# Reordering GpSimd's gathers and scatters in the expert phase: by units, eight units ahead, sixteen row buffers

## What was changed

GpSimd gathers eight units before the first scatter, into sixteen row buffers. Then, unit by unit, it writes the unit's two scatters, each behind its own wait, and gathers the unit eight further on. The `ys` buffers, eight as before, rotate by unit (four units deep) with semaphores by unit. `spot_hot`, which lay behind the twelve row buffers, has memory of its own.

```diff
-            NX = 12
+            NX, AHEAD = 16, 8
             free_w = attn_w[:].rearrange("p m s k n -> p (m s k n)")
-            spot_hot = free_w[:, NX * 2 * D:NX * 2 * D + SB * P].rearrange("p (s n) -> p s n", n=P)
+            spot_hot = sb("spot_hot", [P, SB, P], F16, part)
             xg = [free_w[:, i * 2 * D:(i + 1) * 2 * D] for i in range(NX)]
...
-            ys = [[[sb(f"ys{i}_{t}_{q}", [P, D], F32, part) for q in range(2)] for t in range(2)] for i in range(2)]
+            ys = [[sb(f"ys{i}_{q}", [P, D], F32, part) for q in range(2)] for i in range(4)]
...
-            landed = [[sem(f"landed{i}_{q}") for q in range(2)] for i in range(2)]
+            landed = [[sem(f"landed{i}_{q}") for q in range(2)] for i in range(4)]
...
-                for i in range(2):
+                for i in range(4):
                     for q in range(2):
-                        sp.wait_ge(landed[i][q], 32 * (E // 4))
+                        sp.wait_ge(landed[i][q], 16 * (UNITS // 4))
...
-                for u in range(6):
+                for u in range(AHEAD):
                     for q in range(2):
                         gather(u, q)
                 pool.wait_ge(rows_zero, 16 * TOPK * B)
-                for pair in range(E // 2):
+
+                for u in range(UNITS):
                     for q in range(2):
-                        pool.wait_ge((y_act, y_dve)[q], 2 * pair + 2)
-                        for t in range(2):
-                            add_rows(2 * pair + t, q)
-                        u = 2 * pair + 6 + q
-                        if u < UNITS:
-                            for qq in range(2):
-                                gather(u, qq)
+                        pool.wait_ge((y_act, y_dve)[q], u + 1)
+                        add_rows(u, q)
+                    if u + AHEAD < UNITS:
+                        for q in range(2):
+                            gather(u + AHEAD, q)
...
                         act.wait_ge(y_done, u + 1)
-                        if pair >= 2:
-                            act.wait_ge(landed[pair % 2][0], 32 * (pair // 2))
+                        if u >= 4:
+                            act.wait_ge(landed[u % 4][0], 16 * (u // 4))
                         n = column(u, 0)
-                        nc.scalar.activation(ys[pair % 2][t][0][:], bank[BY[0]][:], ACT.Copy,
+                        nc.scalar.activation(ys[u % 4][0][:], bank[BY[0]][:], ACT.Copy,
                                              scale=w_slot[:, n:n + 1]).then_inc(y_act, 1)
...
                         dve.wait_ge(y_done, u + 1)
-                        if pair >= 2:
-                            dve.wait_ge(landed[pair % 2][1], 32 * (pair // 2))
+                        if u >= 4:
+                            dve.wait_ge(landed[u % 4][1], 16 * (u // 4))
```

More of the change, by code:

```diff
@@ L1553, in add_rows @@
                 def add_rows(u, q):
-                    pair, t = unit(u)
                     n = column(u, q)
@@ L1557, in add_rows @@
                                          out_offset=bass.IndirectOffsetOnAxis(ap=dst_row[:, n:n + 1], axis=0),
-                                         in_=ys[pair % 2][t][q][:], in_offset=None)\
-                        .then_inc(landed[pair % 2][q], 16)
-                for u in range(6):
+                                         in_=ys[u % 4][q][:], in_offset=None)\
+                        .then_inc(landed[u % 4][q], 16)
+                for u in range(AHEAD):
                     for q in range(2):
@@ L1721, in _ @@
                         dve.wait_ge(y_done, u + 1)
-                        if pair >= 2:
-                            dve.wait_ge(landed[pair % 2][1], 32 * (pair // 2))
+                        if u >= 4:
+                            dve.wait_ge(landed[u % 4][1], 16 * (u // 4))
                         n = column(u, 1)
-                        v.tensor_scalar(ys[pair % 2][t][1][:], bank[BY[1]][:], w_slot[:, n:n + 1], None, ALU.mult)\
+                        v.tensor_scalar(ys[u % 4][1][:], bank[BY[1]][:], w_slot[:, n:n + 1], None, ALU.mult)\
                             .then_inc(y_dve, 1)
```

## The computation

```python
logits = x @ gate_w.T
probs = jax.nn.softmax(logits, axis=-1)
rw, sel = jax.lax.top_k(probs, TOP_K)
rw = rw / rw.sum(axis=-1, keepdims=True)
...
def per_expert(e, we1, we2, we3):
    mask = sel.T == e
    ...
    buf = jnp.zeros(cap + 1, jnp.int32).at[slot_idx].set(ar_flat)
    flat = buf[:cap]
    valid = ar_cap < fm.sum()
    tok = flat % T
    slot = flat // T
    xs = x[tok]
    h = jax.nn.silu(xs @ we1.T * (xs @ we3.T)) @ we2.T
    w = jnp.where(valid, rw[tok, slot], 0.0)
    return (tok, h * w[:, None])
toks, contribs = jax.vmap(per_expert)(jnp.arange(E), w1, w2, w3)
out = jnp.zeros((T, H), x.dtype).at[toks.ravel()].add(contribs.reshape(-1, H))
```

## Where the time went without the edit

| | before |
|---|---|
| time, median of 3 runs | 1140.94 us (1138.25 to 1141.74) |
| time of the profiled execution | 1138.98 us |
| its span | 1137.2 us |
| PE busy | 918.9 us (81%) |
| DVE busy | 842.3 us (74%) |
| ACT busy | 724.3 us (64%) |
| POOL busy | 521.4 us (46%) |
| mean granted TensorE clock | 0.911 |
| first gather to start of the last scatter | 1021.79 to 1098.54 us |

### One profiled run, no edit

How to read it: one execution, slowest core, us unless ns; L and a number is a source line. 1 busy time by engine, 2 the same in 40 slices (tenths; PEclk the granted TensorE clock), 3 DMA queues, 4 the chain that set the end, 5 groups by cost and what they waited for, 6 DMA issues and landing times. The chain is left out here.

```text
span 1137.2 us, 25918 instructions
## 1 busy us (share of the span) xinstructions
PE 918.9 (81%) x8712; PEld 573.3 (50%) x8712; DVE 842.3 (74%) x1649; ACT 724.3 (64%) x1270; POOL 521.4 (46%) x569
## 2 busy tenths in 40 slices
PE   5661588999984899999999999999999998617630
PEld 3440233444441466666666666666666665316520
DVE  6899588888871578788878888888788878573236
ACT  2568465767752588877887787778877877304320
POOL 1015452000015555865586558655865574215640
PEclk9786789999996999999999999999999999857775
DMA  9950220000004510101110101011101100055459
GB/s 327 379 180 10 74 75 1 0 0 0 0 1 158 204 34 25 44 14 41 34 43 12 39 32 42 12 39 32 41 12 40 33 21 11 20 166 157 162 206 364
DMA packets 56495, 87.69 MB, mean 77 GB/s; under 512 B 5104, under 2 KB 27632, under 8 KB 55408
## 3 DMA queue, kind: packets, MB, share of 16 engines
q1 hardware_dynamic: 50288, 70.09, 18.1%
q0 software_dynamic: 3840, 12.59, 3.3%
q10 hardware_dynamic: 2304, 4.20, 1.0%
HBM read 59.06 MB, written 27.79 MB: 76 GB/s over the span
## 5 line engine op out<-in xcount | busy, mean ns | idle before, releaser
L897 POOL TENSOR_TENSOR sm<-sm,mx 128x512 f32<-128x512 f32 x128 | 138.1, 1099 | 103.5 <-DVE mx L1099 97.5
L973 ACT ACTIVATE pT<-bank 128x512 f32<-128x512 f32 x256 | 139.0, 599 | 31.5 <-PE bank L1247 31.5
L968 ACT ACTIVATE sm<-sm 128x512 f32<-128x512 f32 x256 | 151.0, 641 | 11.0 <-POOL sm L897 10.8
L1247 PE MATMUL bank<-ident_f,sm 128*128 128x128 f32 x1024 | 137.1, 274 | 3.1 <-ACT sm L968 2.7
L1247 PEld LDWEIGHTS bank<-ident_f,sm 128*128 128x128 f32 x1024 | 116.2, 141 | 25.6 <-ACT sm L968 7.6
L1094 DVE TENSOR_TENSOR sm<-bank,amask 128x512 f32<-128x512 f32 x128 | 82.3, 685 | 35.1 <-PE bank L1237 33.9
L1106 DVE TENSOR_REDUCE mx<-bank 128x4 f32<-128x512 f32 x128 | 82.2, 684 | 16.2 <-PE bank L1237 16.2
L556 POOL TENSOR_TENSOR rr<-sc,root 128x1 f32<-128x1 f32 x16 | 8.8, 551 | 171.8 <-DVE sc L642 171.8
L1260 PE MATMUL bank<-pT,vaug 128*32 128x128 f32 x2048 | 82.5, 279 | 0.0
L1110 DVE TENSOR_TENSOR sm<-bank,mx 128x512 f32<-128x512 f32 x128 | 81.8, 681 | 0.0
L1099 DVE TENSOR_REDUCE mx<-sm 128x4 f32<-128x512 f32 x128 | 81.2, 676 | 0.0
(11 more groups left out here) (283 smaller groups left out, 2397.8 us busy)
## 6 DMA issues: line engine op xcount, KB each, us to landing
yrows<-oad SPq DMA_DIRECT2D x32, 256.0 KB, 3.1
attn_w<-yrows SPq DMA_DIRECT2D x16, 512.0 KB, 9.7
w_raw<-experts_dram SPq DMA_DIRECT2D x16, 288.0 KB, 2.9
wsplit<-w_two SPq DMA_DIRECT2D x16, 288.0 KB, 2.1
w_all<-wsplit SPq DMA_DIRECT2D x2, 2304.0 KB, 12.1
x<-x_dram SPq DMA_DIRECT2D x16, 256.0 KB, 6.2
ctxT<-ctxT_dram SPq DMA_DIRECT2D x16, 256.0 KB, 5.7
ctxn<-ctx_dram SPq DMA_DIRECT2D x16, 256.0 KB, 5.3
```

What stands on the lines that cost most here:

```text
L897: nc.gpsimd.tensor_tensor(sm4[n % 4][:], sm4[n % 4][:], bc(mx4[n % 4][:].rearrange("p (h a) -> p h a", a=1), [P, 4, P]), ALU.subtract).the ...
L968: nc.scalar.activation(sm4[n % 4][:], sm4[n % 4][:], ACT.Exp).then_inc(exp_done, 1)
L973: nc.scalar.activation(pT[n % 4][:].rearrange("p h q -> p (h q)"), bank[BP[n % 2]][:], ACT.Copy)\
L1247: ins = nc.tensor.transpose(bank[BP[n % 2]][:, j * P:(j + 1) * P], sm4[n % 4][:, j, :], ident_f[:])
```

## Measured

The edit saved 1.5% of the run time.

The changed kernel takes 1124.65 us (median of four runs, 1122.49 to 1125.35) against 1140.85 us before: a ratio of 0.9848, 95% interval 0.983 to 0.9867, so 1.5% faster. The profiled execution took 1124.77 us with a span of 1123.0 us.

The account below looks back on a forecast made before the run. GpSimd's order of 48 indirect transfers bounds the expert phase; without its waits the last scatter starts 16.7 us earlier and the tail moves along. With under a microsecond for small stalls: 1124.8 us, range 1121.5 to 1131.

Parts of the forecast that it names:

- The loop behind the waits: GpSimd's expert phase: a pair's first scatter asks for both units, with the gathers needed next behind it; 18.0 us in five waits.
- What bounds the phase: Expert phase: GpSimd's 48 indirect transfers in one order bound it; the change removes no transfer, only the waits, 18.0 us.
- The size: End of GpSimd's stream: the last scatter starts at about 1081.8 instead of 1098.54, 16.7 us earlier.
- Are the rows in time?: Scaled rows before their scatters: unit 0's ready by 1040.5 for 1042.1, unit 11's by about 1076 for 1080.5.
- The landing times used: GpSimd's transfers, from start to landing: a gather takes 3.95 us, a scatter 2.72 us.
- The strongest other side: Late gathers through half-clock TensorE and waits for landed buffers hold scatters as before; time stays 1140 us; within 0.3%: chance 0.05.
- about 3 us at the head of each later pair: GpSimd's waits for ScalarE's scaled rows at each pair after the first, whose own wait was 7.65 us.

## Afterwards

### Why the prediction was right

The main cause of the gain: before, GpSimd's single in-order stream of 24 gathers (which fetch the units' rows) and 24 scatters (which write their results) stood still for 18.0 us at five scatters whose rows were not ready, while the gathers that the pipeline needed stood behind those scatters. The change removes these waits. From the first gather to the start of the last scatter, the stretch, the kernel took 76.75 us before and 60.09 after, and the median time fell by 1140.85 - 1124.65 = 16.2 us.

- **The loop behind the waits.** The prediction's cause was that the gathers needed next stand behind a waiting scatter. One turn of the kernel before shows it (start, us, instruction, idle before it):

```profile
1047.04 0.99 POOL L1549 DMA_INDIRECT attn_w<-xrows,src_row  x1 [0.30 <-issue]
1048.33 0.96 POOL L1549 DMA_INDIRECT attn_w<-xrows,src_row  x1 [0.30 <-issue]
1050.41 1.03 PE L1756 MATMUL bank<-ident_h,attn_w 128*128 128x128 f16 x8 [4.31 <-DMA attn_w<-xrows,src_row]
1052.33 1.04 PE L1756 MATMUL bank<-ident_h,attn_w 128*128 128x128 f16 x8 [0.89 <-DMA attn_w<-xrows,src_row]
1056.57 0.69 ACT L1615 ACTIVATE ys<-bank,w_slot 128x512 f32<-128x512 f32 x1
1057.53 1.00 POOL L1556 DMA_INDIRECT yrows<-ys,dst_row  x1 [3.08 <-ACT ys L1615]
```

  The first two lines gather unit 6; they could leave only after the first pair's scatters had begun at 1044.44. In the kernel's code TensorE transposes unit 6 before it finishes unit 3, three steps behind. So TensorE waited for unit 6, unit 3's row came at 1057.26, and the next pair's scatter waited for that row. The first wait, 7.65 us, is of another kind: the pipeline was still filling, only six units stood ahead of this scatter, and it asked for units 0 and 1.

- **What bounds the phase.** The prediction said: GpSimd's order, not its work. The runs bear this out as a sum. With the usual gap of 0.3 us taken off each wait, 60.09 + 18.0 - 5 x 0.3 = 76.6 us, and the kernel before shows 76.75. With the longer lead alone, 4.0 us in two waits were left: 63.5 against 63.46. With the order by units alone, 5.7 us in two: 65.2 against 65.43. With only the waits split by unit, 9.9 us in five: 68.5 against 68.67. Every kernel is the bare stream of issues plus what GpSimd waits for rows. For one engine that works in order such a sum is bookkeeping; that it sets the kernel's time is shown by the medians, which fall in the same order as the stretches: 1140.85, 1135.33, 1129.97, 1126.9 and 1124.65 us for 76.75, 68.67, 65.43, 63.46 and 60.09.
- **The size.** The last scatter was to start 16.7 us earlier. Counted from the first gather it started 16.66 us earlier. The predicted time of 1124.8 us and the measured 1124.65 differ by less than the spread of the runs, so that they lie so close is luck: the first gather alone started anywhere from 1021.79 to 1026.05 us in the profiled executions.
- **Are the rows in time?** This was the condition on which all hung. The timeline of VectorE and ScalarE after the change (start, us, instruction, idle before it) shows ScalarE's first write of a scaled row, its write for unit 8, and VectorE's last write:

```profile
1041.01 0.69 ACT L1612 ACTIVATE ys<-bank,w_slot 128x512 f32<-128x512 f32 x1
...
1070.06 0.69 ACT L1612 ACTIVATE ys<-bank,w_slot 128x512 f32<-128x512 f32 x1
...
1077.45 0.75 DVE L1721 TENSOR_SCALAR ys<-bank,w_slot 128x512 f32<-128x512 f32 x1 [2.07 <-DMA yrows<-ys,dst_row]
```

  Unit 0's row is complete at 1041.70 us and its scatter starts at 1044.37: 2.7 us to spare, where the prediction had 1.6. Unit 8's (the second line) is complete at 1070.75, and its scatter starts at 1075.24. Unit 11's last row is complete at 1078.20 and leaves at 1084.16, 6.0 us later. VectorE sat idle for 2.07 us before it, at the end for the scatter four units back to land. ScalarE began its write from the same matmuls at 1076.39, so the landing itself cost about 1.1 us. The prediction had this row at about 1076 us, which is 1078.3 when counted from the later first gather. That it came at 1078.20 is partly luck: the pipeline was about a microsecond faster than predicted, and the wait for the buffer took that back. The rotating buffers do delay a row, then, but no scatter waits for it.
- **The landing times used.** The prediction used 2.72 us for a scatter and 3.95 for a gather, from start to landing. After the change scatters took 2.7 to 3.3 us and gathers 3.2 to 4.5, so both terms were too short for some transfers; the spare time of the rows covered it. The Trainium skill, "DMA: Bandwidth & Descriptors", section "Anatomy of one DMA — SWDGE (gpsimd) path", gives a fixed cost of about 2.0 us plus the bytes over 436 GB/s; for 256 KB that is an estimate of 2.6 us. The scatters of this trace lie somewhat above it, at 3.0 us in the median, and the gathers further, at 3.6, by the table of transfers below (the last number).

```profile
attn_w<-xrows,src_row POOLq DMA_INDIRECT x24, 3.6
yrows<-ys,dst_row POOLq DMA_INDIRECT x24, 3.0
```

- **The strongest other side did not come.** It was that late gathers, TensorE at half its clock in thin stretches and the wait for landed buffers would hold the scatters as before. TensorE's waits for gathers fell from 19.1 us in ten (first line, before) to 8.3 us in seven (second line, after), and its granted clock rose in the middle of the phase, as the last section shows:

```profile
PE bank L1756 <- DMA attn_w<-xrows,src_row: 19.1, 10, 4.4
PE bank L1752 <- DMA attn_w<-xrows,src_row: 8.3, 7, 4.4
```

  The wait for landed buffers was a real danger, though. With the longer lead alone, where these buffers still rotate by pair, a scatter that took 4.75 us to land held a later row, and GpSimd waited 1.48 us for the rows behind it.
- **What it read too coarsely.** It put about 3 us at the head of each later pair. The trace of the kernel before has 3.08, 3.04, 3.45 and 0.76 us, and at the last pair none; the total of 18.0 us, and so the forecast, does not depend on this.
- **Which part did it.** The prediction took the change as one. The runs divide it: with the longer lead alone the kernel took 1126.9 us, with the order by units alone 1129.97, with only the wait split by unit 1135.33. Either the lead or the order breaks most of the loop (13.29 and 11.32 of the 16.66 us in the stretch); together they close what is left. The split wait, which is a part of the order by units, alone reaches 8.08 of its 11.32 us. With twelve row buffers instead of sixteen the changed kernel took 1124.18 us: its gathers of units 6 and 7, which reuse the buffers of units 0 and 1, started without more than the usual gap of 0.3 us. The four additional buffers did nothing.

### What to carry to other kernels

When one in-order engine issues both the loads that feed a pipeline and the stores that drain it, look at what stands behind each wait: a store that waits also holds the loads behind it, and these delay the next store. Let each store wait only for its own data, count the bare issues as the floor (here 47 steps of 1.28 us), and put the loads far enough ahead to reach it. That can be more than the depth of the pipeline: here, with four steps, a lead of six units left 5.7 us of waits even in the order by units, and a lead of eight left none. A longer lead need not ask for more buffers, if the first ones are free by the time that they are needed again.

### What was not expected of the hardware

TensorE's granted clock differed with the order of GpSimd's transfers. The first two lines are the stretches 1030 to 1044 and 1044 to 1080 us of the kernel before; the third, in a fence of its own, is 1044.37 to 1064.99 us after the change (busy us and instructions of PE, PEld, DVE, ACT and POOL, then the granted clock, the DMA share and GB/s):

```profile
1030.00:1044.00 14.00, 14.00 (x188) 12.56 (x187) 6.10 (x14) 9.04 (x19) 5.26 (x6) 0.83 0.45 134
1044.00:1080.00 36.00, 22.53 (x244) 17.83 (x241) 10.30 (x21) 12.50 (x26) 23.04 (x24) 0.75 0.48 162
```

```profile
1044.37:1064.99 20.62, 19.24 (x280) 14.95 (x277) 11.46 (x25) 13.80 (x31) 15.74 (x16) 1.00 0.63 211
```

Before, with the engine waiting for late gathers in most turns, the mean was 0.75, between the two levels of 1.2 and 2.4 GHz; after, with TensorE busy for 19.24 of 20.62 us, it was 1.00, the full 2.4 GHz. From 1044 to 1080 us, the stretch of the second line, it was 0.97 after the change and 0.91 with only the wait split by unit.

The clock shows in the pipeline's own part of a turn. These are the transposes of unit 8 and ScalarE's write of unit 5, first before, then with only the wait split by unit:

```profile
1064.91 1.03 PE L1756 MATMUL bank<-ident_h,attn_w 128*128 128x128 f16 x8 [0.41 <-DMA attn_w<-xrows,src_row]
1069.61 0.69 ACT L1615 ACTIVATE ys<-bank,w_slot 128x512 f32<-128x512 f32 x1
```

```profile
1063.64 0.62 PE L1756 MATMUL bank<-ident_h,attn_w 128*128 128x128 f16 x8 [0.89 <-DMA attn_w<-xrows,src_row]
1066.52 0.69 ACT L1615 ACTIVATE ys<-bank,w_slot 128x512 f32<-128x512 f32 x1
```

From line to line it is 4.70 us before, with a mean granted clock of 0.58, and 2.88 us with the split wait, with 1.00. This is the third turn, whose wait vanished unexpectedly with the split wait: unit 5's row was complete at 1067.21 us and its scatter started at 1067.81. By an estimate from these rows, a step as long as before would have brought the row 1.82 us later, after that start. So the clock is likely a part of why that kernel gained 8.08 us instead of the 5 expected; how much of the difference it makes up is not shown.
